# Layer 3's row factors from four row groups of TensorE, and a new order for POOL's first and last tiles

### Which function is being tuned?

```python
x_proj = einsum('bnd,hdf->bhnf', x, W)            # 8 heads of 16
e_src = einsum('bhnf,hf->bhn', x_proj, a_src)
e_dst = einsum('bhnf,hf->bhn', x_proj, a_dst)
e = leaky_relu(e_src[..., :, None] + e_dst[..., None, :], 0.2)
e = e + (beta * log(prior + EPS))[:, None, :, :]  # prior is adj
e = where(adj > 0, e, neg_inf)
attn = softmax(e, axis=-1)
h = einsum('bhij,bhjf->bhif', attn, x_proj)
return h.reshape(B, N, D) @ W_out.T
```

### What was edited?

Row factors: the weights `w3w` that project to the exponents are laid out so that partition p holds head p mod 8 (before, head p div 16). A head's factor then stands in each of the four groups of 32 partitions, and one product reads 32 partitions instead of 128. The two halves of a head, and two heads taken together, use different groups. Shared tiles: chunks with two POOL tiles are 3, 5, 9 and 12 (before 2, 5, 9, 11 and 13), so POOL has 20 tiles and VectorE 44. ScalarE copies the factors of heads 7 and 2 after chunk 1's POOL tile, not after chunk 0's. TensorE transposes group 0's sums ahead of chunk 13, not of chunk 14.

```diff
-SHARED = (2, 5, 9, 11, 13)
+SHARED = (3, 5, 9, 12)
+G0_DONE = 13
+ROW_TILE = 32
...
-                def row_factors(h, dst):
-
-                    for i in range(NH):
-                        cs = slice(i * HALF, (i + 1) * HALF)
-                        if h == 2:
-                            pe.wait_ge(S["r3_ready"], i + 1)
-                        last = mm(dst[i], ident[:, h * DH3:h * DH3 + 1].broadcast_to((P, P)), tB[:, cs],
-                                  start=True, stop=True)
-                    last.then_inc(S["r3_psum"], 1)
+                def row_factor(h, dst, i, group):
+
+                    rs, cs = slice(group * ROW_TILE, (group + 1) * ROW_TILE), slice(i * HALF, (i + 1) * HALF)
+                    at = group * ROW_TILE + h
+                    return mm(dst[i], ident[rs, at:at + 1].broadcast_to((ROW_TILE, P)), tB[rs, cs],
+                              start=True, stop=True)
+
+                def row_factors(heads, dsts):
+
+                    for at, (h, dst) in enumerate(zip(heads, dsts)):
+                        for i in range(NH):
+                            last = row_factor(h, dst, i, (2 * at + i) % 4)
+                        last.then_inc(S["r3_psum"], 1)
...
+                pe.wait_ge(S["r3_ready"], NH)
                 pe.wait_ge(S["sums3_read"], 1)
-                row_factors(2, slots[2])
-                row_factors(3, accs)
+                row_factors((2, 3), (slots[2], accs))
                 pe.wait_ge(S["v3_ready"], 1)
-                row_factors(0, slots[0])
-                row_factors(1, slots[1])
+                row_factors((0, 1), slots)
                 pe.wait_ge(S["fac3_ready"], 1)
-                row_factors(7, accs)
+                row_factors((7,), (accs,))
                 for n in range(CHUNKS3):
                     g, c = n // T, n % T
                     if n == T - REFILL:
 
                         for k in range(3):
                             pe.wait_ge(S["p3_ready"], VECTOR_ORDER.index((T - 1, k)) + 1)
-                            row_factors(4 + k, slots[k])
-                    if n == CHUNKS3 - 2:
+                            row_factors((4 + k,), slots[k:k + 1])
+                    if n == G0_DONE:
 
                         pe.wait_ge(S["o3_ready"], 1)
                         pe.wait_ge(S["p3_ready"], VECTOR_ORDER.index((CHUNKS3 - 1, 0)) + 1)
...
-                    if n == 0:
+                    if n == 1:
                         keep_factors(7, accs)
                         act.wait_ge(S["p3_ready"], VECTOR_ORDER.index((1, 2)) + 1)
                         keep_factors(2, slot[2])
...
-                v.tensor_copy(w3w[:, 0, :].rearrange("p (h f) -> p h f", h=H3), spread(w3[:, P:P + H3], DH3))
-                v.tensor_copy(w3w[:, 1, :].rearrange("p (h f) -> p h f", h=H3), spread(w3s[:], DH3))
+                v.tensor_copy(w3w[:, 0, :].rearrange("p (f h) -> p f h", h=H3), repeat(w3[:, P:P + H3], DH3))
+                v.tensor_copy(w3w[:, 1, :].rearrange("p (f h) -> p f h", h=H3), repeat(w3s[:], DH3))
...
-                v.tensor_scalar(diag3[:], ident[:].rearrange("p (h f) -> p h f", f=DH3)[:, :, 0], dmax3[:, 0:1], None,
+                v.tensor_scalar(diag3[:], ident[:, 0:H3], dmax3[:, 0:1], None,
```

### Where does the old version spend its time?

The page is one execution under the profiler, slowest core; times in us unless marked ns, Lnnn a source line. Parts: engine busy times, 40 slices in busy tenths (PEclk is TensorE's granted clock), DMA queues, the critical chain, the costliest instruction groups (busy, mean ns, idle before and its releaser), DMA issues.

```text
span 325.9 us, 5213 instructions; the slowest of 8 cores (321.9 to 325.9 us)
## 1 busy us (share of the span) xinstructions
PE 270.4 (83%) x2001; PEld 146.1 (45%) x2009; DVE 246.7 (76%) x470; ACT 209.8 (64%) x302; POOL 145.5 (45%) x76
## 2 busy tenths in 40 slices
PE   4585998889776577978889999999999878978665
PEld 4251222113115347956657777777755312322214
DVE  1539697778996839785799888887676899999043
ACT  2213779998752379544489888888232799999602
POOL 4081355673446000007999990000000279999900
PEclk9769999999997857997999999999999979998779
DMA  7993000000001000001430000000000000000001
GB/s 154 268 329 126 2 0 3 0 0 2 0 2 50 17 0 0 2 1 56 139 130 2 2 0 2 2 3 2 2 1 0 0 0 2 0 3 0 0 2 64
DMA packets 3913, 11.15 MB, mean 34 GB/s; under 512 B 688, under 2 KB 944, under 8 KB 3888
## 3 DMA queue, kind: packets, MB, share of 16 engines
q1 hardware_dynamic: 3456, 9.90, 9.9%
q10 hardware_dynamic: 432, 0.92, 1.1%
HBM read 10.29 MB, written 0.52 MB: 33 GB/s over the span
## 4 chain that ended last, share of the span: by engine, by line
PE 50%; DVE 23%; ACT 13%; issue 8%; POOL 4%; DMA 2%; SPq 0%; DVEq 0%; ACTq 0%
PE psum L414 11%; PE psum L589 6%; PE acc L609 5%; PE psum L430 5%; POOL tiles L400 4%; ACT tiles L947 4%; DVE ring L1118 3%; ACT tiles L948 3%; PE psum L577 3%; PE acc L724 3%; PE acc L517 2%; PE acc L577 2%; DMA xin<-in_x 2%; DVE bnst L1006 2%; ACT ring L816 2%
## 5 line engine op out<-in xcount | busy, mean ns | idle before, releaser
L400 POOL TENSOR_TENSOR tiles<-tiles,edge 128x1024 f32<-128x1024 f32 x21 | 49.3, 2386 | 65.4 <-ACT tiles L948 65.4
L381 POOL TENSOR_SCALAR maskB<-v 128x1024 bf16<-128x1024 int32 x8 | 28.9, 3632 | 45.2 <-DVE hn L1031 44.8
L816 ACT ACTIVATE ring<-psum 128x1024 f32<-128x1024 f32 x32 | 32.0, 1019 | 16.3 <-PE psum L501 16.3
L724 PE MATMUL acc<-tiles,v 128*32 128x512 f32 x132 | 36.0, 690 | 4.0 <-POOL tiles L400 4.0
L1255 DVE CUSTOM_DVE_ANT_0 ring<-psum,maskB 128x1024 f32<-128x1024 f32 x32 | 38.7, 1215 | 0.0
L888 ACT ACTIVATE ring<-ring,small 128x1024 f32<-128x1024 f32 x32 | 36.5, 1142 | 2.9 <-DVE small L1255 2.9
L373 POOL TENSOR_TENSOR xs<-xs,tC 128x512 f32<-128x512 f32 x13 | 20.5, 1574 | 32.6 <-DVE tC L1128 32.5
L414 PE MATMUL psum<-ident,ring 128*128 128x128 f32 x256 | 33.4, 273 | 0.0
L414 PEld LDWEIGHTS psum<-ident,ring 128*128 128x128 f32 x256 | 29.4, 141 | 5.7 <-issue 1.8
L1357 DVE SCALAR_TENSOR_TENSOR ring<-psum,vn,edge 128x1024 f32<-128x1024 f32 x24 | 29.2, 1276 | 2.3 <-PE psum L683 1.9
L724 PE MATMUL acc<-ring,v 128*32 128x512 f32 x96 | 28.3, 755 | 2.9 <-DVE ring L1357 2.7
(11 more groups left out here) (245 smaller groups left out, 658.6 us busy)
## 6 DMA issues: line engine op xcount, KB each, us to landing
edge<-in_adjT SPq DMA_DIRECT2D x8, 512.0 KB, 13.6
v<-in_adj SPq DMA_DIRECT2D x8, 512.0 KB, 3.4
rows<-in_rows ACTq DMA_DIRECT2D x1, 640.0 KB, 12.6
xin<-in_x SPq DMA_DIRECT2D x2, 256.0 KB, 5.4
out<-xs SPq DMA_DIRECT2D x2, 256.0 KB, 2.2
wT<-in_matrices SPq DMA_DIRECT2D x1, 320.0 KB, 14.1
wT<-in_matrices ACTq DMA_DIRECT2D x1, 256.0 KB, 4.2
w<-in_L_gnn_W SPq DMA_DIRECT2D x2, 64.0 KB, 13.3
```

What stands on the lines that cost most here:

```text
L400: pool.tensor_tensor(tile, tile, edge[:, n % T, :], ALU.mult).then_inc(S["p3_pool"], 1)
L724: last = mm(sums3[32 * h:32 * h + 32, i * HALF:(i + 1) * HALF], v3[:, c, 4 * g + h, :], tile3(n, h)[:, i * HALF:(i + 1) * HALF], start=Fal ...
L816: go(ring[:, u % RING, :], slot[slot0(u)], ACT.Exp, scale=SCALE).then_inc(S["e0_done"], 1)
```

### How fast was the old version?

| what | before |
|---|---|
| median of 3 runs | 328.7 us (326.92 to 329.34) |
| profiled execution | 327.73 us |
| its span, slowest core | 325.9 us (all cores 321.9 to 325.9) |
| busy PE, DVE, ACT, POOL over the span | 270.4, 246.7, 209.8, 145.5 us |
| busy PE, DVE, ACT, POOL in 258.2 to 275.0 us | 11.9, 16.8, 16.6, 13.4 us |
| granted TensorE clock in 249.3 to 258.2 | 1.00 |
| granted TensorE clock in 258.2 to 275.0 | 0.90 |
| granted TensorE clock in 305.0 to 312.6 | 0.77 |

### Did it help?

Faster: a run takes 3.0% less time than it did.

The changed kernel took 318.9 us (median) against 327.8 us for the kernel before on the same chip: a ratio of 0.9703 with a 95% interval of 0.9659 to 0.9748, or 9.7 us less by that ratio. The ratios here are taken over the runs in which no die of the chip ran slow (one run of the changed kernel did, at 340.2 us), so they are not the quotients of the medians. The profiled execution has a span of 317.4 us on its slowest core (core 5), against 325.9 us.

What follows compares the result with a forecast made beforehand. Layer 3's weighted sums were taken as fed by two streams, POOL behind ScalarE and VectorE, and ended by TensorE. Earlier starts and ends summed to about 9 us off 328.7, predicting 320.0 us, range 317.0 to 324.5 us.

Steps and rivals of the forecast that it cites:

- the forecast's sum: Layer 3's weighted sums: last products end at 308 to 309 instead of 317.9, about 9 us off 328.7 in all.
- Four K=32 products: Heads 2 and 3 at the start of layer 3's sums: about 1.1 us; ScalarE starts its copy 2.6 us sooner.
- The mis-sized term: POOL's stream in layer 3's sums: ends at 303 to 304 instead of 309.8, 6 to 7 us sooner.
- The gap in front of POOL's tile: Early in POOL's stream: 3.44 us moves one tile later and shrinks to about 1.7 us through the later copies.
- VectorE's wait of 7.76 us: VectorE's wait for group 0's transposes disappears; its last tile comes near 305.0 us, before 313.7.
- The last two chunks' products: TensorE's 5.32 us of products begin near 304 instead of 312.60 and end at 308 to 309 instead of 317.9.
- The strongest way to no gain: TensorE loses full clock throughout the stage: sixteen chunks at 3.36 us from 259 end near 319, time about 330 us.

### Why was the prediction right?

The main cause of the 9.7 us is that VectorE no longer waits for group 0's transposes. Before, TensorE's program had them behind chunk 13's products, which waited for POOL's tiles, and VectorE idled 7.76 us for them ahead of its last two tiles; in the changed kernel nothing is left of this wait. Two parts of the change remove most of it, each without the other. With the transposes put ahead of chunk 13 and nothing else, VectorE waited 1.46 us and the kernel took 322.2 us, 6.0 us less than before. With everything but that move, chunk 13 needed one POOL tile instead of two, VectorE waited 1.96 us and the kernel took 321.9 us, 6.4 us less. The K=32 products alone left 5.48 us of the wait and brought 2.8 us.

On top of the transposes' new place the K=32 products bring another 2.5 us (ratio to the kernel before 0.9740 for both, 0.9816 for the place alone), and the sharing of tiles about 1 us more (0.9704 against 0.9740, intervals that overlap). The later copies bring nothing that can be measured: without them the ratio is 0.9704, with them 0.9703.

Part of the gain is TensorE's clock, which the forecast's sum did not have. "The stage" below runs from the start of VectorE's scaling of the values to the start of ScalarE's last copy of the sums: 68.31 us before and 58.93 us after, on the slowest core. On three cores of before TensorE kept its clock in chunks 13 to 15, and there the stage took 65.0 us. So about 3.3 of the 9.4 us came with the clock. What brought the clock back isn't shown.

- Four K=32 products were forecast to take 1.1 us and to start ScalarE 2.6 us sooner. They ran from 250.21 to 251.34 us, 1.13 us where the four K=128 products took 3.70 us, and ScalarE waited 1.26 us instead of 3.69 us, 2.43 us less. Right, to 0.2 us. The Trainium skill (TensorE: Matmul & The Clock Gate, Why this matters for your kernels) states that products sliced into distinct row groups run concurrently and gives 3.07 times for four of K=32 and 512 columns; this trace agrees in kind and shows a little more, 3.70 over 1.13, 3.3 times.
- POOL was forecast to end 6 to 7 us sooner, from an earlier start, a gap shrunk by the later copies, and one tile fewer. It ended 4.0 us sooner (56.20 us into the stage, before 60.20 us). This is the term that was mis-sized. The start came 2.42 us sooner, the gap shrank by 1.91 us, and the tile saved 2.35 us, as forecast; but the forecast added these to the end of the stream as if nothing stood between. In the middle ScalarE copies head 6's factor and group 0's sums, and both copies wait for TensorE (1.46 and 0.79 us). The first waits for the K=32 products that spread head 6's factor. These wait in turn for VectorE's tiles of group 0, and they took 2.07 us at a granted clock of 0.50, where those for head 4 took 1.13 us at 1.00. POOL then idled 1.66 and 1.55 us where it had idled 0.53 us, 2.7 us more. With the K=32 products alone POOL's second tile came 4.24 us sooner and its last ended only 2.5 us sooner. The mis-sized term did not carry the sum, in which VectorE's last tile came after POOL's; so it did on the chip, by 0.16 us.
- The gap in front of POOL's tile was forecast to shrink from 3.44 to 1.7 us; it is 1.53 us. But the copy order has no share in that: with the copies back behind chunk 0 it is 1.61 us, one tile earlier. The earlier products shrink it: ScalarE's copy of head 7's factor, which head 2's follows, waited 1.71 us for TensorE before and doesn't wait now.
- VectorE's wait of 7.76 us was forecast to go, with its last tile near 305.0 us, counted in the profile of the kernel before. The wait went to nothing; the last tile ended 56.36 us into the stage, 306.0 us in that count, 1 us late, after waits of 0.45 and 0.44 us for TensorE's products, which free its ring slots, and 0.25 us of issue.
- The last two chunks' products were forecast to begin near 304 and to end at 308 to 309 us in that count (304 and their old 5.32 us make 309.3, a little beyond it); they end near 308.5 us. They began 0.9 us later than forecast but took 3.68 us: the granted clock was 1.00, where it had been 0.69 in these products before. So a start that was put too early and a clock that the sum did not have cancelled in part, and that the sum of 9 us comes so near the measured 9.7 us is in part luck.
- The strongest way to no gain was TensorE at the low clock through the whole stage. In the middle the granted clock did fall, to 0.78 between 258 and 275 us and 0.76 between 275 and 290 us, where it had been 0.90 and 1.00 in these stretches before. The chain of waits runs through some of these slow products. But VectorE, whose last tiles released the end, idled 1.14 us in all between its first tile and group 0's normalisation, so by estimate they cost the end no more than that on this core.

Parts of such a change overlap. The transposes' place is worth 6.0 us alone and 3.3 us as the last part added, because the new sharing also takes a POOL tile out of chunk 13: in the old place VectorE waits 1.96 us for the transposes with it, and 5.48 us with the K=32 products alone.

### What carries over to other kernels?

TensorE took the transposes only behind the products that stood ahead of them in its program, and these waited for POOL. So ask of each transpose or copy which slow stream its place ties it to, and move it ahead of the last instruction that waits for that stream. An earlier start of one stream is worth at the end only what the other streams that hand it buffers and factors in the middle let through; follow those handovers before adding start and end gains. When a wait goes, the products behind it may also get their clock back, so a product's time taken from a row at the low clock isn't a constant.

### What was not expected of the hardware?

The cores of one execution did not agree on TensorE's clock at the end of the stage. In the profiled execution of the kernel before, the last two chunks' products took 3.69 us on three cores, 5.32 to 5.38 us on four and 6.66 us on one, all with 2.67 or 2.68 us of idle time ahead of them; in the changed kernel they took 3.68 to 3.69 us on all eight. The stage (from VectorE's scaling of the values to ScalarE's last copy of the sums) ran from 65.0 to 69.3 us over the cores before, so 3.3 to 4.3 us on the slower cores came with the clock of chunks 13 to 15. The idle time right before the products doesn't decide it: in the kernel with everything but the transposes' new place it was 2.67 or 2.68 us too, and they took 3.69 us on all eight cores; with the K=32 products alone, after the same idle time, they took 5.21 to 5.38 us on all eight. What does decide it isn't shown.

The clock also fell early on. In the changed kernel TensorE idled 4.34 us before it started the sums, and those four one-row products took 3.77 us at a granted clock of 0.50, where before they took 1.98 us after 1.11 us of idle time. The cheaper products are only a part of that idle time, since the sums also wait for ScalarE's copy of head 7's factor, which the change moves behind chunk 1's tile: with the copies back behind chunk 0 the idle time was 2.11 us, and the one-row products took about 2.0 us on four cores, the slowest among them, and 3.77 or 3.78 us on the other four. What the slow products cost isn't isolated by a run.
